# Two-layer recurrent block: the prelude by batches between the first layer's beginning, the layers written out, the score maxima kept in PSUM

## The edit

Prelude: the loops over batches and the meetings 1 and 2 go, and so does meeting 3 of the first layer. All engines run through a written order in which the statistics, the norm, the transposes, `u`, `delta` and `y` of eight batches alternate with the first layer's columns, rotary tables, scan weights and first q and k. The reciprocal root of the variance is taken by batch rather than for all 32 tiles at once. The clipped half of softplus (`relu_delta`) moves from VectorE to ScalarE and from `y_all` to `work`; the rows of parameters are loaded from ScalarE's queue rather than from SP's. The transposed scan weights go through two banks, not four. The logarithm follows when two batches each have had their exponential; the addition follows on VectorE.

Layers: the loop over the two layers is written out, so that offsets by layer are constants; the loop over batches 1 to 6 inside remains.

Tile loop: the maxima are written into PSUM bank 1, where k was projected, rather than into `mx` in SBUF. For that, VectorE waits for its own norm of k, and TensorE's transposes of k into bank 1 wait for both products of the tile before.

```diff
@@ tile loop @@
-                        dve.tensor_reduce(mx[:, c], bank[4 + eo][:, :].rearrange("p (r k) -> p r k", k=KEYS), AX.X, ALU.max).then_inc(max_done.sem, 1)
+                        dve.tensor_reduce(bank[1][:, c], bank[4 + eo][:, :].rearrange("p (r k) -> p r k", k=KEYS), AX.X, ALU.max).then_inc(max_done.sem, 1)
                         dve.wait_ge(max_done.sem, max_done.at(it, 2 * m + eo + 1))
-                        dve.scalar_tensor_tensor(out=negmax[:, c], in0=mx[:, c], scalar=-1.0, in1=qn[:, eo], op0=ALU.mult, op1=ALU.mult).then_inc(negmax_done.sem, 1)
+                        dve.scalar_tensor_tensor(out=negmax[:, c], in0=bank[1][:, c], scalar=-1.0, in1=qn[:, eo], op0=ALU.mult, op1=ALU.mult).then_inc(negmax_done.sem, 1)
...
                         if behind:
                             invert_sums(it, m - 1)
+                        if ahead:
+                            dve.wait_ge(k_normed.sem, k_normed.at(it, m + 2))
                         maxima(m, 0)
...
             def turn_qk(it, m, w):
                 t, done = ((rot_q, q_rotated), (rot_k, k_rotated))[w]
                 pe.wait_ge(done.sem, done.at(it, m + 1))
+                if w:
+                    pe.wait_ge(negmax_done.sem, negmax_done.at(it, 2 * m))
@@ layers, on every engine @@
-            with pe.Fori(0, LAYERS) as l:
+            for l in range(LAYERS):
@@ prelude: VectorE @@
+            x_statistics(0)
+            x_statistics(1)
+            norm_x(0)
+            x_statistics(2)
+            norm_x(1)
+            x_statistics(3)
+            wait_alone(dve, cols_copied, 1)
+            u_of(0)
+            norm_x(2)
...
+            x_statistics(6)
+            copy_columns(0)
+            u_of(3)
+            norm_x(5)
+            x_statistics(7)
+            scale_rotary(0)
+            sum_squares(0, 0, 0)
+            u_of(4)
+            norm_x(6)
+            sum_squares(0, 0, 1)
+            norm_k(0, 0)
+            u_of(5)
+            norm_x(7)
+            dve.wait_ge(rot_scaled.sem, rot_scaled.at(0, 6))
+            rotate_q(0, 0)
+            u_of(6)
+            u_of(7)
+            scale_w1(0)
+            for i in range(QUARTERS):
+                dve.wait_ge(delta_ln.sem, i + 1)
+                dve.tensor_tensor(quarter(delta, i), quarter(delta, i), quarter(relu_delta, i), ALU.add).then_inc(delta_done, 1)
+            wait_alone(dve, delta_done, QUARTERS)
@@ prelude: TensorE @@
+            turn_x(0)
+            turn_x(1)
+            project_u_delta(0)
+            turn_x(2)
+            project_u_delta(1)
+            turn_x(3)
+            project_u_delta(2)
+            pe.wait_ge(layer_weights_loaded, 16 * NLW)
+            project(0, 0, 1)
+            project(0, 0, 0)
+            turn_x(4)
+            project_u_delta(3)
+            turn_wbc(0, 0)
+            turn_wbc(0, 1)
...
+            project_u_delta(6)
+            project_u_delta(7)
+            b1_products(0)
@@ prelude: ScalarE @@
                 act.activation(batch(delta, b), bank[5][:, :], ACT.Abs, bias=cols[:, R_BD:R_BD + 1]).then_inc(delta_abs.sem, 1)
+                act.activation(batch(relu_delta, b), bank[5][:, :], ACT.Relu, bias=cols[:, R_BD:R_BD + 1]).then_inc(delta_relu.sem, 1)
...
+            copy_xT(7)
+            softplus_start(6)
+            softplus_start(7)
             for i in range(QUARTERS):
+                wait_alone(act, delta_exp, 2 * (i + 1))
                 act.activation(quarter(delta, i), quarter(delta, i), ACT.Ln, bias=1.0).then_inc(delta_ln.sem, 1)
@@ prelude: GpSimd @@
+            pad()
+            x_rstd_of(0)
+            x_rstd_of(1)
+            x_rstd_of(2)
+            copy_state(0)
+            pad_tokens()
+            x_rstd_of(3)
+            for b in range(1, 4):
+                copy_state(b)
+                x_rstd_of(b + 3)
+            start_y(0)
+            x_rstd_of(7)
+            copy_state(4)
+            rsqrt(0, 0, 0)
...
```

More of the change, by code:

```diff
@@ L136, in build @@
         xn = cut(MT, P)
-        relu_delta = y_all
+        relu_delta = work
         cut = Cut(0)
@@ L356, in build @@
         b1_product_done = count("b1_product_done", 1)
+        b1_added = count("b1_added", 1)
+        wbc_copied = count("wbc_copied", 4)
         TU, SU = MT, NSH
@@ L509, in build @@
         z_product_done = count("z_product_done", 1, True)
-        z_final_done = count("z_final_done", 1)
+        z_final_done = Count(delta_exp, 1, False, NB)
         z_stored = [sem("z_stored_even"), sem("z_stored_odd")]
@@ L589, in _ @@
             load_attention(0)
+            sp.dma_start(rot_raw[:], I["rotary"].rearrange("k (m p) d -> p k m d", p=P)).then_inc(tables_loaded, 16)
+            bc0 = 2 * P + P * NS
+            for i, src in enumerate((I["L0_attn_A"], I["L0_attn_b"][2 * P:bc0].rearrange("(d s) -> d s", s=NS),
+                                     I["L0_attn_b"][bc0:bc0 + P * NS].rearrange("(d s) -> d s", s=NS))):
+                sp.dma_start(abc_all[:, i], src).then_inc(tables_loaded, 16)
             sp.wait_ge(memsets_done, 6)
             load_ffn(0)
-            for nth in range(1, 3):
-                meet(sp, "sp", nth)
             def shift(b):
@@ L634, in _ @@
                 sp.dma_start(dst, src).then_inc(second_weights_loaded, 16)
-            for nth in range(8, 10):
+            for nth in range(5, 7):
                 meet(sp, "sp", nth)
@@ L677, in _ @@
                 pool.memset(before[:, e, 0:e], 1.0).then_inc(constants_made, 1)
[L679 to L683, removed]
+            for c in (k_rotary_parts, e_stored):
+                pool.sem_inc(c.sem, c.per)
@@ new lines, in rsqrt @@
+            def rsqrt(it, m, w):
+                n = 2 * m + w
+                h8 = slice(w * HEADS, (w + 1) * HEADS)
+                if m >= 1:
+                    pool.wait_ge(rnorm_done.sem, rnorm_done.at(it, n - 1))
+                wait_alone(pool, sumsq_done.sem, sumsq_done.at(it, n + 1))
+                pool.tensor_scalar(sumsq_c[:, h8], sumsq[:, m % 2, h8], 1e-24, 1.0, ALU.max, ALU.mult).then_inc(sumsq_clipped.sem, 1)
+                pool.wait_ge(sumsq_clipped.sem, sumsq_clipped.at(it, n + 1))
+                pool.wait_ge(exp_done.sem, exp_done.at(it, 2 * (m - 1)))
+                pool.tensor_tensor(rnorm[:, m % 2, h8], sumsq_c[:, h8], pow_half[:, 0:HEADS], ALU.pow).then_inc(rnorm_done.sem, 1)
@@ new lines, in sum_q, with pad, pad_tokens, x_rstd_of @@
+            def sum_q(it, m):
+                pool.wait_ge(q_rotary_parts.sem, q_rotary_parts.at(it, m + 1))
+                pool.tensor_tensor(rot_q[:, 0], rot_q[:, 0], rot_q[:, 1], ALU.add).then_inc(q_rotated.sem, 1)
+            def pad():
+                pool.memset(kT[:, :, KT_HIGH - WIN:KT_HIGH], 0.0)
+                pool.memset(edge, 0.0)
+            def pad_tokens():
+                pool.memset(hpad[:, 0:WIN + 1], 0.0).then_inc(tokens_padded.sem, 1)
+            def x_rstd_of(b):
+                i = slice(b * MT, (b + 1) * MT)
+                wait_alone(pool, x_aggr_done, b + 1)
+                pool.tensor_scalar(x_var[:, i], x_mv[:, i, 1], EPS, 1.0, ALU.add, ALU.mult).then_inc(x_var_done, 1)
+                pool.wait_ge(x_var_done, b + 1)
+                pool.tensor_tensor(x_rstd[:, i], x_var[:, i], pow_half[:, i], ALU.pow).then_inc(x_rstd_done, 1)
@@ L684, in _, with copy_state @@
+            def copy_state(b):
                 wait_alone(pool, xT_copied.sem, xT_copied.at(b, 1))
                 pool.tensor_copy(batch(state, b), batch(xt0, b))
[L686 to L693, removed]
@@ L695, in _ @@
-            with pool.Fori(0, LAYERS) as l:
-                pool.memset(hpad[:, 0:WIN + 1], 0.0).then_inc(tokens_padded.sem, 1)
-                pool.memset(kT[:, :, KT_HIGH - WIN:KT_HIGH], 0.0)
-                pool.memset(edge, 0.0)
[L701 to L740, removed]
@@ new lines, in start_y @@
+            def start_y(b):
+                wait_alone(pool, u_done.sem, u_done.at(b, 1))
+                pool.tensor_scalar(batch(y_all, b), batch(u_all, b), cols[:, R_D:R_D + 1], 1.0, ALU.mult, ALU.mult).then_inc(y_added.sem, 1)
+            pad()
[8 more added lines that the diff above has]
+                x_rstd_of(b + 3)
@@ new lines, in _ @@
+            start_y(0)
+            x_rstd_of(7)
+            copy_state(4)
+            rsqrt(0, 0, 0)
+            start_y(1)
+            copy_state(5)
+            rotate_k(0, 0)
+            start_y(2)
+            copy_state(6)
+            start_y(3)
+            rsqrt(0, 0, 1)
+            copy_state(7)
+            start_y(4)
+            sum_q(0, 0)
+            for b in range(5, NB):
+                start_y(b)
+            for l in range(LAYERS):
+                it0 = l * NB
+                if l:
+                    pad()
+                    pad_tokens()
+                    rsqrt(it0, 0, 0)
+                    rotate_k(it0, 0)
+                    sum_q(it0, 0)
+                    rsqrt(it0, 0, 1)
+                    meet(pool, "pool", 3)
```

(268 more changed lines are left out.)

265 lines of the change are left out of this document (73 added, 192 removed).

## What the kernel has to compute

```python
xn = layernorm(x)
# block 1: a selective scan with 16 states per feature
u, delta, B, C = split(xn @ W.T + b)
delta = softplus(delta)
h[t] = exp(A * delta[t]) * h[t-1] + B[t] * u[t]
s = sum_over_states(C[t] * h[t]) + D * u
# block 2: two layers (DEPTH = 2) of local attention and a gated feed-forward part
for l in range(2):
    q, k, v = split(shift_token(y) @ wqkv[l])       # y is xn at first; 8 heads of 64
    q, k = rotary(l2norm(q) * q_scale[l]), rotary(l2norm(k) * k_scale[l])
    # window of 64: a query sees its own window and the one before, masked
    y = y + softmax(8 * q @ k.T + mask) @ v @ wo[l]
    y = y + feed_forward(layernorm(shift_token(y)))
x = x + s * silu(y)
# blocks 3 and 4 follow in the same way (a gated product and a small attention with experts)
```

## Baseline

| what | us |
|---|---|
| median of 3 runs | 1652.91 (1652.26 to 1655.29) |
| the profiled execution's own time | 1654.01 |
| span of the profiled execution | 1652.3 |
| TensorE busy | 1479.9 (90%) |
| VectorE busy | 1300.5 (79%) |
| GpSimd busy | 964.0 (58%) |
| ScalarE busy | 876.2 (53%) |

### Profiler output for the unedited kernel

One profiled execution on the slowest core, in us unless ns is written; L12 is line 12 of the kernel. 1 busy time (PEld: TensorE's weight loads), 2 busy tenths in 40 slices (PEclk: granted clock), 3 DMA queues, 4 the chain that ended last, 5 costly groups with the idle time before them and its releaser, 6 DMA issues. The chain is left out here.

```text
span 1652.3 us, 32419 instructions
## 1 busy us (share of the span) xinstructions
PE 1479.9 (90%) x10076; PEld 894.6 (54%) x10076; DVE 1300.5 (79%) x2727; ACT 876.2 (53%) x2103; POOL 964.0 (58%) x1003
## 2 busy tenths in 40 slices
PE   2489999999979959999999997989999999899995
PEld 1245556556553325655565553454555566676764
DVE  4669999999975539999999995655576668889864
ACT  1457777777762237777777773233334343444543
POOL 3369898998961049989989982133233353544410
PEclk9789999999998979999999998979999999999998
DMA  4001100101010010110100115000000000000001
GB/s 133 6 20 31 23 22 22 29 19 29 23 34 29 0 34 17 30 29 19 29 22 17 28 24 158 0 1 1 0 0 0 1 1 1 1 1 0 0 1 51
DMA packets 35682, 36.59 MB, mean 22 GB/s; under 512 B 6207, under 2 KB 25750, under 8 KB 35606
## 3 DMA queue, kind: packets, MB, share of 16 engines
q1 hardware_dynamic: 35606, 35.64, 8.5%
HBM read 14.66 MB, written 2.10 MB: 10 GB/s over the span
## 5 line engine op out<-in xcount | busy, mean ns | idle before, releaser
L1007 ACT ACTIVATE scratch<-bank,big,scratch 128x128 f32<-128x128 f32 x512 | 233.8, 477 | 62.8 <-DVE big L1325 62.8
L712 POOL TENSOR_TENSOR scratch<-scratch,pow_half 128x8 f32<-128x8 f32 x128 | 212.1, 1657 | 11.9 <-POOL scratch L708 2.6
L962 ACT ACTIVATE scratch<-bank 128x512 f32<-128x512 f32 x192 | 117.1, 610 | 170.2 <-PE bank L1822 116.8
L745 POOL TENSOR_TENSOR big<-big 128x512 f32 (+1 forms) x128 | 164.1, 1282 | 8.8 <-DVE big L1343 8.4
L1817 PE MATMUL bank<-scratch 128*128 128x512 f32 x256 | 143.1, 643 | 29.1 <-DMA scratch<-big 16.9
L1336 DVE TENSOR_TENSOR_SCAN big<-big,bank 128x512 f32<-128x512 f32 x128 | 155.2, 1212 | 2.3
L1172 ACT ACTIVATE scratch<-bank,scratch 128x512 f32<-128x512 f32 x128 | 82.0, 685 | 135.4 <-PE bank L2182 114.0
L2182 PEld LDWEIGHTS bank<-scratch 128*128 128x128 f32 x1024 | 123.9, 194 | 29.5 <-issue 23.1
L1878 PE MATMUL bank<-big,scratch 128*128 (+1 forms) x256 | 132.5, 599 | 0.0
L1927 PE MATMUL bank<-big,scratch 128*128 (+1 forms) x256 | 131.4, 595 | 0.3 <-DVE big L1343 0.3
L2182 PE MATMUL bank<-scratch 128*128 128x128 f32 x1024 | 125.4, 278 | 5.1 <-DVE rot_raw L1700 3.2
(11 more groups left out here) (252 smaller groups left out, 3423.4 us busy)
## 6 DMA issues: line engine op xcount, KB each, us to landing
scratch<-scratch SPq DMA_DIRECT2D x112, 128.0 KB, 2.3
big<-in_L_attn_x SPq DMA_DIRECT2D x16, 256.0 KB, 4.5
scratch<-in_L_attn_W SPq DMA_DIRECT2D x4, 512.0 KB
scratch<-big SPq DMA_DIRECT2D x16, 128.0 KB, 2.3
out<-scratch SPq DMA_DIRECT2D x4, 512.0 KB, 3.2
scratch<-big SPq DMA_DIRECT2D x16, 127.8 KB, 2.3
scratch<-in_L_ffn_wqkv SPq DMA_DIRECT2D x2, 768.0 KB
scratch<-in_L_attn_h_w SPq DMA_DIRECT2D x4, 256.0 KB
```

Of the source, the lines that this page charges most:

```text
L712: pool.tensor_tensor(rnorm[:, m % 2, h8], sumsq_c[:, h8], pow_half[:, 0:HEADS], ALU.pow).then_inc(rnorm_done.sem, 1)
L745: pool.tensor_tensor(batch(y_all, b), batch(y_all, b), ch[:, s % 2], ALU.add).then_inc(y_added.sem, 1)
L962: ins = act.activation(out_ap, in_ap, ACT.Copy)
L1007: ins = act.activation(probs[:, eo, r], bank[4 + eo][:, r * KEYS:(r + 1) * KEYS], ACT.Exp, scale=rnorm[:, m % 2, HEADS + h:HEADS + h + 1], ...
```

## A guess before measuring

The prediction took VectorE to bound the stretch before the first tile loop and TensorE's idle time to cap the tile loop's gain. 1652.9 - 33 - 19 gave about 1601 us, 8 in 10 between 1580 and 1617.

## Measured

Run time went down by 4.4%.

The changed kernel takes 1580.12 us (median of 4 runs, 1578.71 to 1582.34), the kernel before 1652.81 us beside it; the ratio is 0.9559 with a 95% interval from 0.9542 to 0.9575. So 72.7 us are saved, where 52 were forecast, and the time lies at the low edge of the stated range (1580 to 1617 us).

A forecast was written before the change was run, and what follows sets the result against it.

The forecast's parts named there:

- The product would fall from 0.65 to about 0.2 us, 0.9 us of VectorE a tile: Tile loop: with maxima in PSUM, the small product behind them falls from 649 ns to about 0.2 us.
- TensorE is busy 97% of the loop, so at most its idle 0.38 us a tile can come back, 24 us in all; I counted 19: Tile loop: TensorE, busy 348.92 of 360 us, caps the gain at 24 us over 64 tiles; 19 us counted.
- VectorE bounds the prelude, so the loop starts at 10.64 + 44.86 = 55 us, 33 us earlier: Before the first layer's tile loop: VectorE's 44.86 us of work bounds; first matmul moves from 88.12 to about 55 us.
- this chain: End of the stretch before the first tile loop: logarithm and addition stay serial, which kept the forecast from taking more.
- The second layer's beginning stays as it is: Beginning of layer 2: claimed unchanged, with no saving counted.
- Feed-forward parts and last block unchanged: Feed-forward halves and last block: claimed to stay as they are, with no saving counted.
- The other side: the k transposes wait 1.3 us a tile for the maxima: Tile loop: k transposes' new wait costs TensorE 1.3 us in 64 tiles, adding 85 us, about 1705 us; slower: 0.03.

## Looking back

### Why the prediction was 21 us short

The kernel takes 1580.1 us rather than 1652.8. The main cause is a VectorE instruction of four elements a partition: the product that turns the score maxima into `negmax` read two operands from SBUF and ended when GpSimd's running instruction ended, in 651 ns (median); with the maxima in PSUM it takes 161 ns. It runs twice in each of 64 tiles, and VectorE set the pace there. With the maxima alone put back into SBUF the kernel took 1623.2 us, so 43.1 of the 72.7 us are this; the other 30 are the rest of the change, and nearly all of them fall before the first layer's tile loop, whose first scan came 29.2 us earlier.

- *The product would fall from 0.65 to about 0.2 us, 0.9 us of VectorE a tile.* Right in mechanism and size: 0.161 us, 0.98 us a tile. In the kernel before, too, the shortest of the 128 products took 0.166 us, so the length is a wait and not the product's own work. The Trainium skill says the same in "SBUF — State Buffer", section "Who interferes with whom": a VectorE instruction with two SBUF inputs contends with a GpSimd instruction that reads SBUF, for a pair of ports that is an exclusive lock, while one with at most one SBUF input outside the two-port modes does not contend. The trace agrees, with 651 against 161 ns.
- *TensorE is busy 97% of the loop, so at most its idle 0.38 us a tile can come back, 24 us in all; I counted 19.* This is the step that failed. A tile of the loop took 12.32 us before and 11.67 after, so 0.65 us a tile came back, 42.3 us in all. Busy time was taken for work that cannot shrink. With the same matmuls TensorE was busy 348.92 of 360 us of the loop before, which is 11.94 us a tile, and 344.30 of 345 us after, 11.65 a tile: 0.29 us of "busy" vanished with the waits, beside 0.36 us of idle time. The page of the profile says that the ends of matmuls are modelled, and rows show where a wait hides in them. The transposes of q wait for GpSimd's sum, which in the kernel before waited 22.6 us in 360 for VectorE. The projection of k runs ahead of them; first the kernel before, then the changed one:

```profile
301.18 1.02 PE L1817 MATMUL bank<-scratch 128*128 128x512 f32 x2
...
302.54 0.66 PE L1829 MATMUL bank<-ident,scratch 128*128 128x128 f32 x4 [0.34 <-POOL scratch L732]
```
```profile
260.90 1.02 PE L1893 MATMUL bank<-scratch 128*128 128x512 f32 x2
```

In the changed kernel the transposes follow at 261.76 us, so from the projection to the transposes it was 1.36 us before and is 0.86 now. Of these 0.50 us only 0.34 were counted as idle; the rest is that the transposes now begin 0.16 us before the projection's recorded end, while behind the wait they begin after it.

Two runs show which engine was the bound. The four masking matmuls of a tile take 0.24 us, an estimate from the spacing of the matmuls in the changed trace (253.72 to 253.96 us); without them the kernel before still took 1650.7 us, 2.7 less, with tile loops of 394.3 and 394.4 us, as long as with them. And with two extra reductions of 0.492 us a tile on VectorE the changed kernel went up to 1620.9 us, though the product stayed at 162 ns. So VectorE was the bound, and the forecast should have counted its 0.9 us a tile down to where TensorE issues without gaps. The last 0.33 of the 0.98 us did not come back: without the masking matmuls the changed kernel's tile loops took 4.4 us less, so TensorE is part of the new limit, and what the rest is stays open.

The Trainium skill warns against judging TensorE by its busy share in "Perfetto Trace Analysis", section "Identifying the Most-Contended Engine": the busy share of matmuls is no good measure of how close TensorE is to its limit, while for VectorE occupancy is a fair one. The trace agrees: VectorE, busy 95.6% of the loop before, was the limit, and TensorE with 96.9% was not. The reason that the Trainium skill gives there is that pipelined instructions look smaller; here the matmuls behind waits looked larger, 11.94 against 11.65 us a tile.

- *VectorE bounds the prelude, so the loop starts at 10.64 + 44.86 = 55 us, 33 us earlier.* The first matmul of the loop came at 55.75 us, but that is luck, and this matmul was a badly chosen mark. The eight clipped sums that left VectorE, about 0.75 us each, were not subtracted from the 44.86 us. And VectorE is the bound only in part: it is busy 30.65 of the 36.50 us up to 48.20, but 8.38 of the 19.40 us from there to the first scan. What ends last is ScalarE's table load and four logarithms until 61.18 us; TensorE's next projection waits 5.01 us for the copies behind them. The first scan came 29.2 us earlier. The forecast named this chain but gave it no price.
- *The second layer's beginning stays as it is.* It lost 2.2 us. From the layer's first projection to the loop's first matmul 15.69 us became 14.08. Before, ScalarE's table load of 1.28 us stood ahead of the squares for which VectorE waited; in the changed kernel it comes later, ahead of the first decay, and the first scan follows the first matmul after 9.1 us as before. The first projection, which waits for the weights' transfer, started 7.84 us after the feed-forward part rather than 8.54. No run separates these causes.
- *Feed-forward parts and last block unchanged.* Right: the first feed-forward part takes 86.8 us from its opening memset to its last VectorE addition in both traces; the last stretch is 2.0 us longer in the profiled execution, which was the longest of its four (1582.34 us).
- *The other side: the k transposes wait 1.3 us a tile for the maxima.* It didn't come. In 345 us TensorE idles 0.4 us before the transposes of q and k together, and that for GpSimd's sum of q. In the timeline the second product of a tile is done at 258.30 us, while GpSimd's sum of k, for which these transposes wait anyhow, ends at 258.92.

### What to carry to other kernels

Where a tiny VectorE instruction takes as long as what is left of a GpSimd instruction, count its SBUF operands and move one into PSUM: on the engine that sets the pace, here 0.65 of the 0.98 us a tile came back. A matmul's busy time can contain waits, so TensorE's idle time is no ceiling for what another engine can give back; put a filler of known length on the engine that you suspect, and see whether the time comes back. Here 0.98 us of filler a tile on VectorE cost 0.61 us a tile in the first layer. In a prelude, add up the last chain through the engines with its table loads, not the busy time of one engine.

### What the runs showed of the hardware

What looks like the same stall works against the change in the prelude, on an instruction with one tile and two columns as operands; no run varied it. The norm of the last batch, four instructions that took 1.11 us for the first batch, took 3.72 us while GpSimd rotated k; the rows of the timeline of the changed kernel:

```profile
15.75 1.11 DVE L1278 TENSOR_SCALAR scratch<-big,scratch 128x128 f32<-128x128 f32 x4 [1.60 <-PEq L1867]
...
43.20 3.72 DVE L1278 TENSOR_SCALAR scratch<-big,scratch 128x128 f32<-128x128 f32 x4
43.21 1.09 POOL L690 TENSOR_TENSOR scratch<-scratch 128x512 f32<-128x512 f32 x1
44.25 0.64 POOL L691 TENSOR_TENSOR scratch<-scratch 128x256 f32<-128x256 f32 x1
44.85 0.64 POOL L692 TENSOR_TENSOR scratch<-scratch 128x256 f32<-128x256 f32 x1
45.57 1.26 POOL L694 TENSOR_TENSOR scratch<-scratch 128x512 f32<-128x512 f32 x1
```

The four end at 46.92 us, with the last of GpSimd's instructions at 46.83, and TensorE idled 3.48 us for them. TensorE's granted clock was 1.00 (2.4 GHz) from 11.70 to 43.20 us and 0.50 (1.2 GHz) from 47.80 to 49.80, behind this idle time; a pair of projections took 1.92 us there and 1.02 us for the batch before.

And VectorE went on sooner where the loop over layers is written out: its first copy of layer 2 came 3.97 us after its idle time began with that loop, and 0.37 us with the layers written out. It was hidden in both, since the rotary tables wait for the weights' transfer:

```profile
581.93 0.18 DVE L1251 COPY scratch<-abc_all 128x24 f32 x1 [3.97 <-issue]
```
```profile
528.09 0.18 DVE L1331 COPY scratch<-abc_all 128x24 f32<-128x24 f32 x1 [0.37 <-issue]
```

The first of these two rows is of the kernel before, the second of the changed kernel.
